# Attention on one core: scores and maxima in rings of their own, exponentials by half

## What was changed

Maxima get a ring of their own: two slots of two banks (4 and 6), shared with two small uses that VectorE reads (gates and counts). Scores are placed by half units, each in one bank of a ring of three single banks (1, 2, 3), shared with all the other uses; each exponential of 1024 columns becomes two of 512, each with its own wait and its own signal. Weighed values keep one bank (0), so that the first weighing of a pair of quads waits until the pair before has been copied out. In the order of TensorE the maximum now stands between the two halves of a unit's scores. Several uses stand in other units, as the table at the head of the diff says; the banks of fill-in matmuls change with the rest.

```diff
--- before.py
+++ after.py
@@ -88,13 +88,13 @@
 PAIR_COLS = 2 * (HEAD_DIM + 1)
 PREPARED, PREPARED_LATER = 6, 4
 
-SHIFT_AT = 3
-USES_AT = {"turn": 5, "project0": 6, "project2": 20, "v": 31,
-           "sums of before": 2, "sums": 24, "tokens": 12, "logits": 15, "gates": 17, "counts": 23}
-USES_LATER = {"turn": 5, "project0": 6}
+SHIFT_AT = (3, 2, 3, 2)
+USES_AT = {"turn": 4, "project0": 5, "project2": 21, "v": 31,
+           "sums of before": 2, "sums": 24, "tokens": 12, "logits": 16, "gates": 18, "counts": 25}
+USES_LATER = {"turn": 7, "project0": 8}
 FIRST_LATER = {"measure first": 3, "measure second": 4, "aggregate": 5}
 STEPS_AT = {"measure first": 0, "measure second": 0, "aggregate": 0, "invert before": 2, "invert": 25,
-            "top": 17, "below": 17, "first": 20, "place": 22, "loc": 25}
+            "top": 18, "below": 18, "first": 21, "place": 25, "loc": 27}
 
 
 def macaron_block_kernel(nc, x, wq_t, wk_t, wv_t, qk_bias, v_bias, wg, w1, w2, rope, identity, count_mats,
@@ -1080,28 +1080,9 @@
 
 
 
-        def ring_order():
-
-            order = [("max", q, j) for q in range(2) for j in range(UNITS)]
-            for q in range(ALL_QUADS):
-                for j in range(UNITS):
-                    order.append(("scores", q, j))
-                    if q + 2 < ALL_QUADS:
-                        order.append(("max", q + 2, j))
-            return order
-
-        RING_ORDER = ring_order()
-        RING_AT = {item: at for at, item in enumerate(RING_ORDER)}
-
-        def ring_bank(item):
-
-            return 2 + 2 * (RING_AT[item] % 3)
-
-        def wait_ring(pe, item):
-
-            if RING_AT[item] >= 3:
-                kind, q, j = RING_ORDER[RING_AT[item] - 3]
-                pe.wait_ge(scores_used if kind == "scores" else max_used, q * UNITS + j + 1)
+        def half_done(q, j, half):
+
+            return scores_used, 2 * (q * UNITS + j) + half + 1
 
         def use_at(b, use):
 
@@ -1116,7 +1097,7 @@
             uses = {}
             for g in range(QUADS):
                 if b * QUADS + g + 1 < ALL_QUADS:
-                    uses[g * UNITS + SHIFT_AT] = ("shift", b * QUADS + g + 1)
+                    uses[g * UNITS + SHIFT_AT[g]] = ("shift", b * QUADS + g + 1)
             if b > 0:
                 uses[USES_AT["sums of before"]] = ("sums", 2 * b - 1)
             uses[USES_AT["sums"]] = ("sums", 2 * b)
@@ -1129,29 +1110,42 @@
                     uses[USES_AT[kind]] = (kind, b - 1)
             return {divmod(at, UNITS): use for at, use in uses.items()}
 
-        def bench_order():
-
-            order = [(("turn", 1), 0)] + [(("project", 1, c), (c + 1) % 2) for c in range(4)] + [(("v", 1), 1)]
-            order.append((("shift", 0), 0))
+        SINGLE_BANKS, PAIR_BANKS = (1, 2, 3), (4, 6)
+        READ_BY_VECTOR = ("gates", "counts")
+
+        def single_order():
+
+            order = [("turn", 1)] + [("project", 1, c) for c in range(4)] + [("v", 1), ("shift", 0)]
             for b in range(BATCH):
                 uses = batch_bench(b)
                 for g in range(QUADS):
-                    q = b * QUADS + g
                     for j in range(UNITS):
-                        pair = q // 2
-                        if (g, j) in uses:
-                            order.append((uses[g, j], pair % 2 if g % 2 == 0 and j < 2 else (pair + 1) % 2))
-                        if g % 2 == 0 and j == 2:
-                            order.append((("weighed", pair), pair % 2))
-            order += [((kind, n), 0) for kind, n in (("sums", ALL_PAIRS - 1), ("tokens", BATCH - 1),
-                                                     ("logits", BATCH - 1), ("counts", BATCH - 1))]
-            return order
+                        order += [("half", b * QUADS + g, j, half) for half in range(2)]
+                        if (g, j) in uses and uses[g, j][0] not in READ_BY_VECTOR:
+                            order.append(uses[g, j])
+            return order + [("sums", ALL_PAIRS - 1), ("tokens", BATCH - 1), ("logits", BATCH - 1)]
+
+        def pair_order():
+
+            order = [("max", q, j) for q in range(2) for j in range(UNITS)]
+            for b in range(BATCH):
+                uses = batch_bench(b)
+                for g in range(QUADS):
+                    for j in range(UNITS):
+                        q = b * QUADS + g
+                        if q + 2 < ALL_QUADS:
+                            order.append(("max", q + 2, j))
+                        if (g, j) in uses and uses[g, j][0] in READ_BY_VECTOR:
+                            order.append(uses[g, j])
+            return order + [("counts", BATCH - 1)]
 
         def bench_done(what):
 
             kind, n = what[:2]
-            if kind == "weighed":
-                return o_kept, n + 1
+            if kind == "half":
+                return half_done(*what[1:])
+            if kind == "max":
+                return max_used, n * UNITS + what[2] + 1
             if kind == "shift":
                 return shift_kept, n + 1
             if kind == "sums":
@@ -1167,17 +1161,20 @@
             return prep_kept, kept_before(n) + (1 if kind == "turn" else prepared_of(n) if kind == "v"
                                                 else projection_at(n, what[-1]))
 
-        BENCH_ORDER = bench_order()
-        BENCH = dict(BENCH_ORDER)
+        SINGLE_ORDER, PAIR_ORDER = single_order(), pair_order()
+        SINGLE_AT = {what: at for at, what in enumerate(SINGLE_ORDER)}
+        PAIR_AT = {what: at for at, what in enumerate(PAIR_ORDER)}
+        BENCH = {what: SINGLE_BANKS[at % 3] for what, at in SINGLE_AT.items()}
+        BENCH |= {what: PAIR_BANKS[at % 2] for what, at in PAIR_AT.items()}
         BENCH |= {("turn", 0): 2, ("v", 0): 7} | {("project", 0, c): 3 + c for c in range(4)}
+        BENCH |= {("weighed", pair): 0 for pair in range(ALL_PAIRS)}
 
         def wait_bench(pe, what):
 
-            at = BENCH_ORDER.index((what, BENCH[what])) if (what, BENCH[what]) in BENCH_ORDER else 0
-            for earlier, bank in reversed(BENCH_ORDER[:at]):
-                if bank == BENCH[what]:
-                    pe.wait_ge(*bench_done(earlier))
-                    return
+            if SINGLE_AT.get(what, 0) >= 3:
+                pe.wait_ge(*bench_done(SINGLE_ORDER[SINGLE_AT[what] - 3]))
+            if PAIR_AT.get(what, 0) >= 2:
+                pe.wait_ge(*bench_done(PAIR_ORDER[PAIR_AT[what] - 2]))
 
 
         def load_x1(sp, n):
@@ -1559,7 +1556,7 @@
             for c in range(2):
                 sp.wait_ge(parts_written[c], (n + 1) * 16 * SLOTS)
             if q >= QUADS:
-                sp.wait_ge(scores_placed, (q - QUADS + 1) * UNITS)
+                sp.wait_ge(scores_placed, 2 * (q - QUADS + 1) * UNITS)
                 if n == 1:
                     sp.wait_ge(unit_written, 16 * ROW_BUFFERS)
             sp.dma_start(qk_ring[:, g, :, :], qk_rows[n % ROW_BUFFERS, g, :, :, :, :, :].rearrange("h s d c t -> (h s d) c t")
@@ -1590,18 +1587,18 @@
             tile, par = max_heads(j)
             if j == 0:
                 pe.wait_ge(quad_loaded[g], loads_of(q))
-            wait_ring(pe, ("max", q, j))
+            wait_bench(pe, ("max", q, j))
             for pair in range(2):
                 first = HEAD_ROWS * (2 * par + pair)
                 rows = slice(first, first + ROWS)
-                i = nc.tensor.matmul(psum[:, ring_bank(("max", q, j)) + pair, :],
+                i = nc.tensor.matmul(psum[:, BENCH["max", q, j] + pair, :],
                                      qk_ring[rows, g, 0, tile * P:(tile + 1) * P], qk_ring[rows, g, 1, :],
                                      start=True, stop=True)
             i.then_inc(max_placed, 1)
 
         def take_max(dve, q, j):
 
-            bank = ring_bank(("max", q, j))
+            bank = BENCH["max", q, j]
             tile, par = max_heads(j)
             if j == 0 and q >= 2:
 
@@ -1651,37 +1648,35 @@
             for part in range(SHIFTS):
                 load_shift_side(sp, q, part)
 
-        def score_pair(pe, q, j):
+        def score_half(pe, q, j, half):
 
             g = q % QUADS
             tile, par = divmod(j, 2)
-            if j == 0:
+            if (j, half) == (0, 0):
                 pe.wait_ge(shift_loaded, (q + 1) * 32)
-            wait_ring(pe, ("scores", q, j))
-            for pair in range(2):
-                first = HEAD_ROWS * (2 * par + pair)
-                rows = slice(first, first + ROWS + SHIFTS)
-                i = nc.tensor.matmul(psum[:, ring_bank(("scores", q, j)) + pair, :],
-                                     qk_ring[rows, g, 1, tile * P:(tile + 1) * P], qk_ring[rows, g, 0, :],
-                                     start=True, stop=True)
-            i.then_inc(scores_placed, 1)
+            wait_bench(pe, ("half", q, j, half))
+            first = HEAD_ROWS * (2 * par + half)
+            rows = slice(first, first + ROWS + SHIFTS)
+            nc.tensor.matmul(psum[:, BENCH["half", q, j, half], :],
```

(35 more changed lines are left out.)

## The program it belongs to

```python
def attention(x):                                   # x: (8, 512, 128), normalized
    xq, xk, xv = [(x @ w.T + b).reshape(8, 512, 16, 8) for w, b in ((wq, bq), (wk, bk), (wv, bv))]
    q, k, v = [t.transpose(0, 2, 1, 3) for t in (rope(xq), rope(xk), xv)]
    scores = einsum('bhqd,bhkd->bhqk', q, k) / sqrt(8)
    return merge_heads(einsum('bhqk,bhkd->bhqd', softmax(scores), v))

def experts(x):                                     # x: (8, 512, 128), normalized
    gate = softmax(x @ Wg); idx = argmax(gate)      # one expert for each token
    # each expert takes its first 256 tokens in order; the others give 0
    return gate[idx] * (relu(dispatched @ w1[idx]) @ w2[idx])

x = x + 0.5 * experts(layernorm(x))
x = x + attention(layernorm(x))
x = x + 0.5 * experts(layernorm(x))
```

## Baseline

| what | value |
|---|---|
| median of three runs (lowest to highest) | 587.65 us (584.25 to 587.85) |
| the profiled execution: its time, its span | 585.26 us, 583.4 us |
| busy TensorE, VectorE, ScalarE, GpSimd | 532.3 (91%), 436.6 (75%), 367.4 (63%), 367.4 (63%) us |
| maxima, L1610: VectorE, 128x1024 | x256, 1219 ns each |
| exponentials, L1673: ScalarE, 128x1024 | x256, 1022 ns each |
| weighing, L1687: TensorE, 128x256 | x2048, 390 ns each |
| the chain that ended last, by engine | TensorE 51%, ScalarE 16%, GpSimd 9%, issue 8%, VectorE 1% |
| VectorE in 40 slices of 14.6 us, tenths busy | 6736554489978899889989989988899980246663 |
| ScalarE in the same slices | 3524433012778887888888888888888889034442 |
| granted TensorE clock, mean | 0.996 |

### Profiler output for the unedited kernel

One profiled execution on the slowest core, in us unless ns is written; L12 is line 12 of the kernel. 1 busy time (PEld: TensorE's weight loads), 2 busy tenths in 40 slices (PEclk: granted clock), 3 DMA queues, 4 the chain that ended last, 5 costly groups with the idle time before them and its releaser, 6 DMA issues.

```text
span 583.4 us, 13215 instructions
## 1 busy us (share of the span) xinstructions
PE 532.3 (91%) x4991; PEld 291.4 (50%) x4991; DVE 436.6 (75%) x941; ACT 367.4 (63%) x520; POOL 367.4 (63%) x576
## 2 busy tenths in 40 slices
PE   8889989899879989999999999999999998999995
PEld 8869889664222323322332322332333232789995
DVE  6736554489978899889989989988899980246663
ACT  3524433012778887888888888888888889034442
POOL 2177778649566676787787787765633514227775
PEclk9989999999999999999999999999999999999999
DMA  9925542351242231141151051141140200124441
GB/s 265 253 60 153 170 150 58 101 150 50 74 170 79 72 112 40 52 151 39 39 167 38 23 161 58 39 130 56 38 117 33 57 20 27 35 67 141 147 129 34
DMA packets 50754, 54.77 MB, mean 94 GB/s; under 512 B 7462, under 2 KB 35903, under 8 KB 50690
## 3 DMA queue, kind: packets, MB, share of 16 engines
q1 hardware_dynamic: 44188, 42.77, 25.0%
q0 software_dynamic: 4096, 8.18, 4.8%
q10 hardware_dynamic: 2406, 2.96, 1.5%
HBM read 32.84 MB, written 18.15 MB: 87 GB/s over the span
## 4 chain that ended last, share of the span: by engine, by line
PE 51%; ACT 16%; POOL 9%; issue 8%; DVE 1%; DMA 1%; POOLq 0%; SPq 0%; DVEq 0%
ACT probs L1673 15%; PE psum L1687 14%; PE psum L1664 7%; PE psum L946 7%; PE psum L1597 6%; PE psum L926 6%; PE psum L370 3%; POOL prep_xn L1401 2%; POOL prep_y L1192 2%; PE psum L1443 2%; DVE neg_max L1610 1%; POOL prep_rstd L1393 1%; PE psum L1702 1%; PE psum L1459 1%; PE psum L906 1%
## 5 line engine op out<-in xcount | busy, mean ns | idle before, releaser
L1610 DVE TENSOR_REDUCE neg_max<-psum 128x2 f32<-128x1024 f32 x256 | 303.4, 1219 | 32.5 <-PE psum L1597 29.7
L1673 ACT ACTIVATE probs<-psum 128x1024 f32<-128x1024 f32 x256 | 256.9, 1022 | 58.3 <-PE psum L1664 56.3
L1687 PE MATMUL psum<-probs,v_ring 128*32 128x256 f32 x2048 | 163.6, 390 | 5.3 <-issue 3.3
L1597 PE MATMUL psum<-qk_ring 24*128 24x512 f16 x512 | 98.4, 384 | 17.9 <-ACT probs L1673 14.1
L1664 PE MATMUL psum<-qk_ring 26*128 26x512 f16 x512 | 99.3, 384 | 2.2 <-DVE neg_max L1610 1.5
L1664 PEld LDWEIGHTS psum<-qk_ring 26*128 26x128 f16 x512 | 24.1, 90 | 107.9 <-issue 66.9
L1687 PEld LDWEIGHTS psum<-probs,v_ring 128*32 128x32 f32 x2048 | 41.6, 108 | 57.5 <-issue 47.6
L946 PE MATMUL psum<-w_sb,hidden 128*128 128x128 f32 x512 | 66.6, 275 | 0.0
L946 PEld LDWEIGHTS psum<-w_sb,hidden 128*128 128x128 f32 x512 | 64.1, 192 | 1.6
L926 PE MATMUL psum<-slot_xn_t,w_ring 128*128 128x256 f32 x256 | 62.2, 386 | 0.9 <-ACT slot_xn_t L953 0.9
L957 ACT ACTIVATE hidden<-psum 128x512 f32<-128x512 f32 x64 | 36.3, 589 | 29.1 <-PE psum L926 29.1
(11 more groups left out here) (195 smaller groups left out, 592.2 us busy)
## 6 DMA issues: line engine op xcount, KB each, us to landing
w_ring<-w SPq DMA_DIRECT2D x32, 256.0 KB, 2.8
qk_ring<-qk_rows SPq DMA_DIRECT2D x31, 256.0 KB, 2.7
qk_rows<-parts SPq DMA_DIRECT2D x46, 128.0 KB
proj<-proj SPq DMA_DIRECT2D x24, 128.0 KB, 2.0
slots<-stage ACTq DMA_DIRECT2D x4, 584.0 KB, 3.0
slot_rows<-slots SPq DMA_DIRECT2D x16, 146.0 KB, 2.3
probs<-x SPq DMA_DIRECT2D x8, 256.0 KB, 5.1
y_rows<-new_rows SPq DMA_DIRECT2D x16, 128.0 KB, 2.2
```

The costliest lines, as they stand in the source:

```text
L1597: i = nc.tensor.matmul(psum[:, ring_bank(("max", q, j)) + pair, :], qk_ring[rows, g, 0, tile * P:(tile + 1) * P], qk_ring[rows, g, 1, :], ...
L1610: nc.vector.tensor_reduce(neg_max[:, q % 2, 2 * par:2 * par + 2, tile], psum[:, bank:bank + 2, :], AX.X, ALU.max, negate=True).then_inc(ma ...
L1673: nc.scalar.activation(probs[:, tile, par::2, :], psum[:, bank:bank + 2, :], ACT.Exp, scale=SCALE).then_inc(scores_used, 1)
L1687: i = nc.tensor.matmul(psum[32 * head:32 * head + 32, BENCH["weighed", pair], columns], v_ring[:, q % QUADS, tile, head, :], probs[:, tile ...
```

## Timing with the edit

Change in run time: +2.1%.

The kernel after takes 598.21 us (597.01 to 601.22), the kernel before 586.73 us in the same comparison: a ratio of 1.0208, interval 1.0176 to 1.0240. The forecast was 572 us.

A forecast was written before the change was run, and what follows sets the result against it. The prediction took VectorE's work as the floor of the attention loop, with about 32 us of idle time in 350. Allowing for ScalarE's added work, TensorE's order and the bank wait, it expected 15 us off: 572 us, range 554 to 594.

The forecast's parts named there:

- cross wait between maxima and exponentials: Attention loop: TensorE's order passes delays between VectorE and ScalarE; TensorE waited 23.2 us for exponentials, VectorE 20.7 us for maxima.
- half of VectorE's idle time: Attention loop: VectorE's work stays as floor, idle about 32 us in 350; about half expected back, 15 us.
- TensorE's order as a tie that stays: Attention loop: an even unit's weighing waits for the exponential before it, and the next maximum stands behind; no separate size.
- 18 us more of ScalarE's time: Attention loop: two half exponentials cost 0.96 to 1.0 us, about 0.07 us more a unit, over 256 units.
- wait for the single weighed bank: Attention loop: one bank of weighed values adds a 0.58 us copy wait in each of eight batches, about 4 us.
- way to the other side: Attention loop: halves don't overlap, ScalarE needs 1.17 us a unit plus side copies; about 603 us; slower by over 1% 0.18.

## Review

### Why the prediction was wrong

The main cause of the slower time: the new arrangement makes TensorE stop for GpSimd and VectorE where it did not stop before, and its clock falls behind many of these stops. Most of the lost time is in the attention loop, which took 359.6 us instead of 349.9, and there the new unit places do it: with the old places put back the loop took 350.0 us. In the loop TensorE waited 12.2 us for GpSimd's shifts and 7.6 us for its normalized rows, instead of 2.2 and 1.4 us. Most of the cost is the clock: with the places left as they are and fill-in matmuls put into the stops, the loop took 352.5 us, and two batches that had the stops but no fall took 44.8 and 44.7 us, as before. The first batch alone stayed 3.3 us longer than before even with the fill-ins.

Ahead of the loop, where 2.2 us were lost, TensorE stops 1.31 us at the third maximum (before 0.52 us), since there are only two slots for maxima, and the clock falls behind it: with the old places alone the kernel still took 594.07 us, and with the turn of the second batch, and six fill-in matmuls, moved ahead of the third maximum as well it took 586.62 us, a ratio to before of 0.9983 (0.9955 to 1.0010). The rest of the change, rings and halves together, is worth nothing either way; its loop, at 351.9 us, still has three falls of the clock, and each batch without a fall differs from before by less than 1 us.

- The prediction said that taking away the cross wait between maxima and exponentials would win half of VectorE's idle time, about 15 us net. This step failed: it counted a wait that goes away as idle time won. The old rings with halves alone take 594.20 us, and the new rings with halves, at old places and without the early stop, 586.62 us. So the new rings, the single weighed bank included, give back some 7.6 us gross. That pays for the halves and no more: a steady batch goes from 44.8 to 45.5 us by the halves and back to about 44.8 by the rings.
- What kept the gain small is seen in two steady batches. In the kernel before (its fourth and fifth batch, 282.3 to 371.8 us) TensorE's weight loads waited for VectorE and ScalarE as follows (us in total, times, longest):

```profile
PEld psum L1664 <- DVE neg_max L1610: 10.3, 24, 0.6
PEld psum L1597 <- ACT probs L1673: 9.5, 20, 0.5
...
PEld psum L1687 <- ACT probs L1673: 1.5, 2, 0.8
```

  In the new rings, with the old places and the turn moved ahead (the same two batches, 285.9 to 375.6 us):

```profile
PEld psum L1660 <- ACT probs L1668: 16.3, 42, 0.5
...
PEld psum L1682 <- ACT probs L1668: 6.4, 13, 0.8
```

  L1597 places maxima, L1664 whole score pairs, L1660 score halves, L1687 and L1682 weigh. The wait did not go, it moved: 21.3 us before, 22.7 us in the new rings. Maxima no longer wait for an exponential by a semaphore, but the score halves do, 42 times, and each maximum stands behind one in TensorE's order. VectorE's wait for maxima in the same two batches of the kernel before:

```profile
DVE neg_max L1610 <- PE psum L1597: 8.3, 22, 0.8
```

  And in those new rings:

```profile
DVE neg_max L1607 <- PE psum L1594: 7.9, 15, 0.9
```

  It fell by 0.4 us in 90, in fewer and longer waits, where half of VectorE's idle time had been forecast. The prediction had named TensorE's order as a tie that stays, and halved the gain for it; the tie took all of it. That it is the order was read from the waits; no run changed it.
- The prediction gave the halves 18 us more of ScalarE's time and took most of it as hidden in idle time. The size was about right (13.7 us more busy), the hiding was not: halved exponentials in the kernel before cost 7.4 us (594.20 against 586.85), though ScalarE was idle a sixth of the loop. Where ScalarE need not wait, a unit starts 0.97 us after the one before it, against 0.92 with whole exponentials. On the cost of an exponential the trace agrees with the Trainium skill: "ScalarE: Activation LUTs", section "What ACT_TABLE_LOAD costs", gives 0.833 ns for an element, and says that back-to-back activations overlap. Here 1022 and 601 ns for 1024 and 512 columns differ by 0.82 ns an element, and back-to-back halves of 601 ns start 0.49 us apart.
- The prediction put the new unit places at nothing, without a reason. This is the largest omission: they cost 9.6 us in the loop of the new rings, and put alone into the kernel before they cost 37 us (623.89 us). They put the turn in unit 4, where TensorE waits for GpSimd's normalized rows, and shifts in unit 2 of every second quad; where counts and places came later, GpSimd's shift behind them came later too: from the second to the seventh batch GpSimd waited 27.9 us for VectorE's step "place" instead of 10.5 us, and 10.6 us with the old unit places.
- The prediction did not price the clock, whose mean was 0.996 before. After, it fell to the 1.2 GHz level (a granted clock of 0.50) in ten stretches between 131 and 466 us. Batches 3 and 6 with two falls took 47.0 us, batches 4 and 5 with none 44.8 and 44.7 us, in the same kernel at the same places. Fill-in matmuls in the stops brought 3 and 6 to 45.7 and 44.5 us. The Trainium skill, "TensorE: Matmul & The Clock Gate", section "HAM oscillation — how this bites in real kernels", tells of a loop whose waits for DMA let the clock fall again and again. The trace agrees in the repetition; the stops ahead of its falls, 1.14 to 1.73 us from the second batch on, are shorter than the waits of that loop.
- The wait for the single weighed bank, put at 4 us for eight waits of one copy, was about 1.0 us in all (the idle time for the copy in the weighing's row of the page after). The count was wrong too: a batch has two pairs of quads, so the bank is taken over 15 times.
- The forecast's way to the other side, halves that each cost their full time so that a unit needs 1.17 us of ScalarE and the time comes to about 603 us, did not come true: a unit takes 0.97 us where ScalarE need not wait. The measured 598 us lies near that figure by another mechanism. Nor does the 603 follow from its terms: 256 units of 1.17 us and the loop's 99 other instructions of ScalarE, 43 us, make 343 us, less than the 350 us that the loop took before.

### What to carry to other kernels

A ring that takes a semaphore away frees an engine only as far as the order of the engine that feeds it allows: look at what stands ahead of the freed work in that queue before you count the idle time as gain. Price each use that a change moves by when its producer is ready, and count a stop of TensorE together with the clock that it may lose: here the old places served the new rings better than the new ones. With fewer slots, look for the places where the queue has nothing else to do, as at the fill of the pipeline, and for small uses that share the slots.

### What the runs showed of the hardware

- Stops of 1.47 and 1.48 us at the same place were followed by a fall of the clock in one batch and not in another. Behind the fall a projection took 1.87 us instead of 1.12, and eight weighings 1.08 instead of 0.64 us.
- A stop of 1.31 us ahead of the loop was followed by 3.4 us at half clock in the kernel after, and by 10.2 us in the same stretch of the kernel with the old places, where the loop then started 5.2 us later still (some of it behind another fall at 115 us):

```profile
132.00:142.00 10.00, 9.84 (x20) 2.53 (x18) 6.38 (x6) 2.65 (x4) 7.26 (x10) 0.51 0.19 62
```

  That window is of the kernel with the old places: TensorE is busy 9.84 of 10 us there, at a granted clock of 0.51, so the fall outlasted the stop by far. In the kernel before with less GpSimd work one stretch at half clock, from 148.8 us, lasted 17.1 us with TensorE busy throughout, and its first batch took 48.7 us instead of 46.5.
